# Decoder layer: four turns of the cross-attention probabilities moved ahead of the turn of the router's rows

**Profiler page.** One profiled execution on the slowest core, in us unless ns is written; L12 is line 12 of the kernel. 1 busy time (PEld: TensorE's weight loads), 2 busy tenths in 40 slices (PEclk: granted clock), 3 DMA queues, 4 the chain that ended last, 5 costly groups with the idle time before them and its releaser, 6 DMA issues.

```text
span 710.3 us, 17343 instructions
## 1 busy us (share of the span) xinstructions
PE 670.6 (94%) x5597; PEld 632.0 (89%) x5620; DVE 417.5 (59%) x1033; ACT 436.1 (61%) x1635; POOL 392.4 (55%) x394
## 2 busy tenths in 40 slices
PE   8997999999889999999888999999999999998787
PEld 8886888888779889999888999999999999997787
DVE  5776777777756789999945443333333342434445
ACT  4537788888878788777655454454636364543432
POOL 8215666666757557777737935999095000006540
PEclk9999999999999999999999999999999999999988
DMA  8567555454409980000411442655342111113331
GB/s 251 157 166 220 136 150 142 126 144 113 120 1 326 384 296 26 30 30 30 149 48 60 137 160 77 201 175 171 104 153 73 55 46 44 45 44 104 105 102 45
DMA packets 95187, 87.84 MB, mean 124 GB/s; under 512 B 31899, under 2 KB 86901, under 8 KB 95125
## 3 DMA queue, kind: packets, MB, share of 16 engines
q1 hardware_dynamic: 85749, 60.86, 28.6%
q0 software_dynamic: 7776, 26.09, 11.3%
q10 hardware_dynamic: 1600, 0.15, 0.2%
HBM read 49.84 MB, written 37.22 MB: 123 GB/s over the span
## 4 chain that ended last, share of the span: by engine, by line
PE 67%; DVE 13%; issue 7%; ACT 7%; POOL 1%; another core or an unknown queue 1%; DVEq 0%; ACTq 0%; POOLq 0%
PE PQ L280 15%; PE PQ L282 14%; PE PQ L281 14%; PE PQ L906 5%; PE PQ L922 3%; PE PQ L848 3%; ACT prob L1370 3%; PE PQ L894 2%; PE PQ L828 2%; DVE ptl L1495 2%; PE PQ L1094 2%; PE PQ L1096 2%; PE PQ L1095 2%; DVE negm L1792 2%; PE PQ L1150 1%
## 5 line engine op out<-in xcount | busy, mean ns | idle before, releaser
L1495 DVE TENSOR_TENSOR htl<-PQ,hth 128x512 fp32r<-128x512 f32 x112 | 74.6, 688 | 133.2 <-ACT hth L1203 120.1
L280 PE MATMUL PQ<-wts,hth 128*128 128x256 f32 x448 | 129.3, 289 | 10.9 <-issue 6.4
L1456 ACT ACTIVATE PQ<-PQ,b_all 128x256 f32<-128x256 f32 x160 | 65.0, 444 | 112.9 <-PE PQ L282 111.6
L282 PE MATMUL PQ<-wts,htl 128*128 128x256 f32 x448 | 126.6, 283 | 0.0
L281 PE MATMUL PQ<-wts,hth 128*128 128x256 f32 x448 | 125.8, 281 | 0.6 <-issue 0.4
L280 PEld LDWEIGHTS PQ<-wts,hth 128*128 128x128 f32 x448 | 85.5, 191 | 12.0 <-issue 8.2
L1282 ACT ACTIVATE prob<-PQ,negm 128x128 f32<-128x128 f32 x256 | 90.6, 381 | 2.9 <-issue 2.0
L570 POOL TENSOR_TENSOR prob<-prob,rden 128x512 f32<-128x512 f32 x64 | 67.2, 1051 | 44.6 <-DVE rden L1626 42.9
L1370 ACT ACTIVATE prob<-PQ,negm 128x77 f32<-128x77 f32 x240 | 74.7, 365 | 26.4 <-DVE negm L1792 26.0
L282 PE MATMUL PQ<-fxh,wts 128*128 128x256 f32 x320 | 88.5, 277 | 0.0
L280 PE MATMUL PQ<-fxh,wts 128*128 128x256 f32 x320 | 88.5, 276 | 0.0
(11 more groups left out here) (239 smaller groups left out, 1986.1 us busy)
## 6 DMA issues: line engine op xcount, KB each, us to landing
slots<-zeros SPq DMA_DIRECT2D x16, 1024.0 KB, 10.1
raw<-in_L_ffn_exp_w_dram POOLq DMA_DIRECT2D x16, 1024.0 KB, 6.1
Q<-turned_q SPq DMA_DIRECT2D x96, 64.0 KB, 2.3
K<-turned_k SPq DMA_DIRECT2D x48, 128.0 KB, 2.5
xf_sb<-slots SPq DMA_DIRECT2D x22, 256.0 KB, 2.7
slots<-y_sb SPq DMA_DIRECT2D x20, 256.0 KB, 2.2
turned_q<-flat_q SPq DMA_DIRECT2D x32, 128.0 KB, 2.5
turned_k<-flat_k SPq DMA_DIRECT2D x8, 512.0 KB, 3.3
```

Source lines behind the costliest of these rows:

```text
L280: pe.matmul(o, lh, rh, start=start, stop=False)
L282: return pe.matmul(o, ll, rh, start=False, stop=stop)
L1456: nc.scalar.activation(half, half, ACT.Gelu, bias=b1_all[:, at:at + 1]).then_inc(f["act"], 1)
L1495: return dve.tensor_tensor(o, whole, high.bitcast(F32), ALU.subtract)
```

**Starting point.**

| what | value |
|---|---|
| median of 3 runs | 713.29 us (712.68 to 715.36) |
| the profiled execution's own time | 712.16 us |
| its span in the profile | 710.3 us |
| TensorE busy, share of the span | 670.6 us, 94% |
| VectorE, ScalarE, GpSimd busy | 417.5, 436.1, 392.4 us |
| granted TensorE clock, mean | 0.992 |
| the turns of the probabilities (L1066) | 215.2 to 356.9 us of the span |

**Reference program.**

```python
def xattn(x, cond):
    q, k, v = x @ w_q, cond @ w_k, cond @ w_v
    attn = softmax(einsum('bqhd,bkhd->bhqk', q, k) * scale)
    return einsum('bhqk,bkhd->bqhd', attn, v) @ w_out + b_out
def ffn(x):
    routing = softmax(x @ router_w + router_b)
    sel_w, sel_idx = top_k(routing, 2)
    ...
x = x + attn(layernorm(x))
x = x + xattn(layernorm(x), ctx)
x = x + ffn(layernorm(x))
```

**Change tried.** The first of the three banks of turned probabilities (four of the ten turns) is made before the router's rows are turned on TensorE, and copied to `pth` before `x3t` is copied on ScalarE. The waits move with them; the other two banks keep their place. VectorE, GpSimd and the transfers are not changed.

```diff
@@ TensorE, cross(i, par, on)
                 last.then_inc(c["o"], 1)
+            def probabilities_turned(k):
+                c0, c1 = TCH[k]
+                flat = prob2[1 - par][:, :, :].rearrange("p h k -> p (h k)")
+                pe.wait_ge(c["pl"], C + (i - 4) * 3 + k + 1)
+                for n in range(c0, c1):
+                    M = vw_rows(n)
+                    last = pe.transpose(cross_t[k][0:M, (n - c0) * P:(n - c0 + 1) * P], flat[:, n * P:n * P + M], ident[:, :])
+                last.then_inc(c["pT"], 1)
+
+            if on[3]:
+                pe.wait_ge(c["nrm"], C + i - 2)
+                probabilities_turned(0)
             if on[5]:
                 pe.wait_ge(c["xn3"], C + i - 4)
...
                 last.then_inc(c["x3T"], 1)
             if on[3]:
-                pe.wait_ge(c["nrm"], C + i - 2)
-                flat = prob2[1 - par][:, :, :].rearrange("p h k -> p (h k)")
-                for k, (c0, c1) in enumerate(TCH):
-                    pe.wait_ge(c["pl"], C + (i - 4) * 3 + k + 1)
-                    for n in range(c0, c1):
-                        M = vw_rows(n)
-                        last = pe.transpose(...)
-                    last.then_inc(c["pT"], 1)
+                probabilities_turned(1)
+                probabilities_turned(2)
@@ ScalarE, cross(i, par, on)
+            def probabilities_high(k):
+                c0, c1 = TCH[k]
+                act.wait_ge(c["pT"], C + (i - 3) * 3 + k + 1)
+                if k < 2:
+                    last = copy(pth[:, c0:c1, :], cross_t[k].rearrange("p (a n) -> p a n", a=4))
+                else:
+                    copy(pth[:, c0, :], cross_t[k][:, 0:P])
+                    last = copy(pth[0:FLAST, c0 + 1, :], cross_t[k][0:FLAST, P:2 * P])
+                last.then_inc(c["ph"], 1)
+
+            if on[3]:
+                act.wait_ge(c["o"], C + i - 3)
+                probabilities_high(0)
             if on[5]:
                 act.wait_ge(c["x3T"], C + i - 4)
                 copy(x3t[:, :, :], cross_x3.rearrange("p (c n) -> p c n", c=DC)).then_inc(c["x3"], 1)
             if on[3]:
-                act.wait_ge(c["o"], C + i - 3)
-                for k, (c0, c1) in enumerate(TCH):
-                    ...
+                probabilities_high(1)
+                probabilities_high(2)
```

More of the change, by code:

```diff
@@ L1059, in cross @@
             if on[3]:
-                pe.wait_ge(c["nrm"], C + i - 2)
-                flat = prob2[1 - par][:, :, :].rearrange("p h k -> p (h k)")
-                for k, (c0, c1) in enumerate(TCH):
-                    pe.wait_ge(c["pl"], C + (i - 4) * 3 + k + 1)
-                    for n in range(c0, c1):
-                        M = vw_rows(n)
-                        last = pe.transpose(cross_t[k][0:M, (n - c0) * P:(n - c0 + 1) * P], flat[:, n * P:n * P + M], ident[:, :])
-                    last.then_inc(c["pT"], 1)
+                probabilities_turned(1)
+                probabilities_turned(2)
             if on[5]:
```

**Effect.** New time over old: 1.0058, so slower.

| what | before | after |
|---|---|---|
| median, runs of both kernels on the same chips | 713.39 us (17 runs) | 718.04 us (17 runs) |
| ratio, 95% interval | | 1.0058 (1.004 to 1.0076) |
| span of the profiled execution | 710.3 us | 717.0 us |
| ScalarE and VectorE in the chain that ended last | 7%, 13% | 13%, 6% |
| two passes of the loop (starts of GpSimd's normalization) | 285.96 to 305.00: 19.04 us | 289.38 to 308.75: 19.37 us |

The account below looks back on a forecast made before the run. It took the cross-attention loop, about 9.5 us a pass, as bound closely by nearly full TensorE and a VectorE-GpSimd loop. 713.3 + 1.5 (late passes) - 0.5 (filled waits) = 714.3 us, range 710.5 to 718.5.

Parts of the forecast that it names:

- the copy of the router's rows near 281.7 us: ScalarE in the cross-attention loop: x3t starts near 281.7 instead of 281.18 us, and the router's product begins 0.3 to 0.5 us later.
- the second maximum come late: VectorE in the loop: the second maximum of the scores may come late, but VectorE waits inside "hot" behind it anyway.
- 0.58 us of slack: First bank of scores, ended at 274.78, maximum read at 275.36: 0.58 us, just more than the delay; most passes keep pace.
- about 0.3 us in each of some five passes: Loop passes where TensorE is the later of the two: 0.3 us each, some five of about 14 passes, 1.5 us.
- 0.5 us come back from the filled waits of TensorE: TensorE's filled waits return little, perhaps 0.5 us, since the wait for x3t replaces them in the same passes.
- opposite extreme: Case at the slow end: 0.4 us lost in each of 14 passes, 719 us; slower by over 0.5% had chance 0.25.
- the sum of 714.3 us: Whole kernel: 713.3 us before, plus 1.5 us for late passes, minus 0.5 us for filled waits.
- the likeliest case, no change within 0.5%: Whole kernel: time within 0.5% of before, chance 0.62, against 0.13 for faster and 0.25 for slower.

**Why the prediction was right in its direction and short in its size.**

The main cause of the measured loss is the order of ScalarE's copies. With the 512-column copy of the probabilities ahead of the copy of the router's turned rows, the latter starts 0.49 us behind that copy, the router's product on TensorE waits for it, and with it the next tile's scores and the rank product that VectorE reads. That order put in alone, with TensorE's order as before, took 719.43 us against 713.23; TensorE's order alone took 712.73. The whole change took 718.04 us against 713.39.

- It put the copy of the router's rows near 281.7 us and the router's product 0.3 to 0.5 us later than before. Right: the wide copy led it by 0.49 us, and TensorE's matmuls waited 0.33 us in every second pass of the middle of the loop.
- It let the second maximum come late, as VectorE waits inside the comparison "hot" anyway. Right as a mechanism. In "hot" VectorE is held until GpSimd has ended its multiplication of 2.27 us; its mean length fell from 1.58 to 1.12 us after the change, and to 0.69 us with two banks ahead, so this slack did take in late arrivals. The Trainium skill, in "SBUF — State Buffer", section "SBUF: two separate sides", says that the port pair of VectorE and GpSimd is an exclusive lock and that a VectorE operation with two inputs in SBUF is held by a GpSimd operation that reads SBUF. The trace agrees: the same comparison took 0.157 us at its shortest and 1.90 us where the multiplication ran.
- It gave the first bank of scores 0.58 us of slack, just more than the delay, so that most passes keep their pace. This step failed in its reason, though every second pass in the middle of the loop did keep its pace. Two things were wrong with it. The slack was read at one consumer, the maximum of the first scores. Two other readings of VectorE come sooner in its program order: the addition of the attention's output, whose wait for TensorE rose from 2.2 to 3.2 us between 230 and 350 us, and the ranks, whose wait rose from 0.9 to 2.9 us and from two to eight places. And the slack of one pass was set against the delay of one pass, though the work runs in rings that close through the wide copy, so that a delay comes back each time round.

  The trace of the changed kernel shows two such rings, alternately. One goes over VectorE: wide copy, copy of the router's rows, router's product, ranks, maximum, exponentials, next wide copy; it took 9.56 us, hardly more than the pitch of 9.52 us before. The other stays on TensorE behind the router's product; the prediction charged 0.3 us where TensorE is the later, but did not follow this way round: wide copy, copy of the router's rows, router's product, next scores, products with the values, first bank turned, next wide copy; it took 9.84 us. What a ring can absorb is how much shorter it is than the pitch of the loop. So every second pass kept its pace and the one between paid 0.3 us: two passes took about 19.4 us in place of 19.04, where 0.49 us had been put into each. A further 0.49 us in each pass, with a second bank ahead, was passed on in full (20.39 us). With ScalarE's order alone every pass in the stretch looked at (270 to 300 us) went round on TensorE and ScalarE.
- It charged about 0.3 us in each of some five passes, 1.5 us. This term was mis-sized, though not in the loop: from the fourth to the last normalization 1.59 us were lost on GpSimd, in four passes of 0.48, 0.43, 0.30 and 0.29 us, and the others lost at most 0.04 us each. What the term left out is the end of the loop. On VectorE's reading of the ranks the last three passes lost 0.43, 0.42 and 0.51 us, which brought what that reading had lost since the start of the loop to 3.29 us, in place of 1.5. About 1.4 us more were lost behind it in a stretch at the lower clock, which the prediction did not have.
- It had 0.5 us come back from the filled waits of TensorE. With TensorE's order alone the kernel was 0.5 us faster in the medians, but the ratio of 0.9984 (0.996 to 1.0009) doesn't tell it from nothing. Beside ScalarE's new order the same edit is worth more: without it the turned bank comes behind the router's rows, ScalarE waits 0.47 us for it, and two passes take 19.81 in place of 19.40 us. The two times, 719.43 and 718.02 us, have intervals that overlap, so this rests on the traces.
- Its opposite extreme, 0.4 us in each of 14 passes and 719 us, was nearer to what happened than the sum of 714.3 us. The range, 710.5 to 718.5 us, held 718.04 us only just, and the likeliest case, no change within 0.5%, wasn't the one that came. That the range held is in part luck: the loss at the end of the loop and the lower clock were not in the sum.

Open: how much of the loss is a second stretch at the lower clock, and whether the new order brings it on. The mean granted clock over all runs was 0.989 for the changed kernel and 0.991 for the kernel before; 0.002 of 713 us is 1.4 us, an estimate of the most that the clock adds. Both profiles of the changed kernel have one beside the stretch that the kernel before also shows at about 350 us (at 372 us in one, at 256 us in the other). But the kernel with ScalarE's order alone has only the one, had a mean clock of 0.991, and lost more; the lower clock isn't needed for the loss. The kernel with TensorE's order alone had no such stretch in its profile, whose 709.21 us was the lowest of its 12 runs. Also open is the 0.3 us in which TensorE stands ahead of the scores in every second pass, before the change as after: no trace shows what it waits for, yet without its 0.32 us the ring on TensorE would take 9.52 us, the old pitch, as an estimate.

**What to carry to other kernels.**

Where an engine's result goes round through others and back to it, compare an added delay with the difference between the loop's pitch and the length of that ring, not with the slack at one arrival. Look for every ring that holds the delayed instruction: here the one over VectorE nearly fitted into the old pitch with the delay in it, and the one that stayed on TensorE did not. The passes at the end of a loop can pay more than those in its middle. An engine that copies for two consumers should serve first the one whose consumer waits, not the one whose input is ready first. When a reordering touches two engines, try each alone: here one half was harmless and the other held the whole loss.

**What was not expected of the hardware.**

The first products of the program, 32 of them from about 6 us on, took 297 ns each in the profiled execution of before and 401 ns in that of the changed kernel, while the rows give a granted clock of 1.00 for 5 to 13 us in both. The first normalization came 2.15 us later in the second. In six profiles it came between 212.87 and 215.09 us; the two latest had the slowest of these products (401 and 388 ns), but 339 ns went with 212.87 us and 298 ns with 213.56 us, so the products aren't shown to be the whole cause. A profile's span can thus differ from another's by half of a small effect before the changed code has begun, so stretches behind a common mark were compared. One execution's clock also fell at 372 us where another's of the same kernel stayed at its full level, with TensorE's idle time ahead of it the same as in the kernel before, 0.68 and 0.47 us.
